# Cross-attention and a routed mixture of experts: a region per expert, tiles scattered as they are routed, deviation applied in the loop

**Profile.** The page is one execution under the profiler, slowest core; times in us unless marked ns, Lnnn a source line. Parts: engine busy times, 40 slices in busy tenths (PEclk is TensorE's granted clock), DMA queues, the critical chain, the costliest instruction groups (busy, mean ns, idle before and its releaser), DMA issues.

```text
span 133.7 us, 2292 instructions
## 1 busy us (share of the span) xinstructions
PE 109.0 (82%) x573; PEld 86.6 (65%) x573; DVE 72.2 (54%) x249; ACT 50.3 (38%) x153; POOL 63.5 (47%) x93
## 2 busy tenths in 40 slices
PE   6979989988999999992999999999999999700000
PEld 6767776986544688862678888888888888300000
DVE  0786589877880031620176666666666666500682
ACT  3328852897304110000255555555555555310000
POOL 3437503598068778720005555566666666650000
PEclk9999999999999999855699999999999999995555
DMA  4999999999999999978911444445554200005995
GB/s 106 295 318 308 323 308 282 228 315 308 315 301 355 351 287 276 331 200 222 247 62 47 129 121 136 126 139 172 155 158 135 86 0 0 0 1 153 279 332 178
DMA packets 32602, 27.03 MB, mean 202 GB/s; under 512 B 2833, under 2 KB 31565, under 8 KB 32590
## 3 DMA queue, kind: packets, MB, share of 16 engines
q1 hardware_dynamic: 30334, 22.67, 60.8%
q0 software_dynamic: 2256, 4.22, 9.2%
HBM read 17.52 MB, written 11.32 MB: 216 GB/s over the span
## 4 chain that ended last, share of the span: by engine, by line
POOL 30%; issue 24%; DMA 19%; PE 9%; DVE 8%; SPq 4%; ACT 2%; POOLq 1%; DVEq 0%; ACTq 0%
POOL results_dram L397 19%; POOL slots_dram L390 8%; DMA mem<-in_ctx_dram 5%; DMA xm_t<-results_dram 5%; DMA slots_dram<-rows,slot 4%; DMA bias_gu<-in_L_ffn_rb_dram 3%; SPq L327 2%; PE bank L667 2%; POOL rstd L354 2%; DMA results_dram<-r_out,slots_in 2%; DVE stats L811 1%; PE bank L434 1%; PE bank L655 1%; SPq L269 1%; PE bank L420 1%
## 5 line engine op out<-in xcount | busy, mean ns | idle before, releaser
L397 POOL DMA_INDIRECT results_dram<-r_out,slots_in x31 | 30.5, 985 | 31.5 <-issue 18.3
L667 PE MATMUL bank<-w_gu,slots_t 128*128 x124 | 33.0, 390 | 0.1
L1040 DVE TENSOR_TENSOR biased<-bank,bias_gu 128x256 f32<-128x256 f32 x31 | 13.2, 425 | 19.5 <-PE bank L667 19.5
L667 PEld LDWEIGHTS bank<-w_gu,slots_t 128*128 128x128 f32 x124 | 21.7, 195 | 2.3 <-issue 0.5
L390 POOL DMA_INDIRECT slots_dram<-rows,slot x16 | 15.7, 979 | 8.9 <-issue 4.6
L782 ACT ACTIVATE r_gated<-biased 128x128 f32<-128x128 f32 x31 | 9.6, 309 | 26.0 <-DVE biased L1040 26.0
L677 PE MATMUL bank<-w_d,r_yt 128*128 x62 | 18.6, 381 | 0.9 <-DVE r_yt L1058 0.9
L776 ACT COPY slots_t<-bank 128x256 f32<-128x256 f32 x31 | 11.6, 375 | 16.0 <-PE bank L655 16.0
L655 PE MATMUL bank<-ident,slots_in 128*128 128x128 f32 x62 | 12.3, 285 | 2.4 <-issue 2.4
L677 PEld LDWEIGHTS bank<-w_d,r_yt 128*128 128x128 f32 x62 | 11.6, 190 | 2.9 <-issue 1.4
L1050 DVE SCALAR_TENSOR_TENSOR r_y<-r_gated,slots_in,biased 128x128 f32<-128x128 f32 x31 | 10.9, 352 | 4.3 <-ACT r_gated L782 0.4
(11 more groups left out here) (106 smaller groups left out, 163.9 us busy)
## 6 DMA issues: line engine op xcount, KB each, us to landing
slots_dram<-empty SPq DMA_DIRECT2D x1, 3999.0 KB, 17.7
slots_in<-slots_dram SPq DMA_DIRECT2D x31, 129.0 KB, 2.3
w_gu<-in_L_ffn_rg_dram SPq DMA_DIRECT2D x8, 256.0 KB, 5.5
w_gu<-in_L_ffn_rw_dram SPq DMA_DIRECT2D x8, 256.0 KB, 5.8
w_d<-in_L_ffn_rw_dram SPq DMA_DIRECT2D x4, 512.0 KB, 5.7
xm_t<-results_dram SPq DMA_DIRECT2D x8, 256.0 KB, 4.8
bias_gu<-in_L_ffn_rgb_dram SPq DMA_DIRECT2D x2, 512.0 KB, 6.0
bias_gu<-in_L_ffn_rb_dram SPq DMA_DIRECT2D x2, 512.0 KB, 6.0
```

The lines of the kernel that those rows point to most:

```text
L397: pool.indirect_dma_start(out=results_dram[:, :], out_offset=bass.IndirectOffsetOnAxis(ap=slots_in[:, c % SLOT_RING, :].bitcast(U32)[:, D: ...
L667: mm = pe.matmul(bank[2 + c % 2][:, 0:2 * F], slots_t[:, c % 2, k, :], w_gu[:, k, bass.ds(expert[c], 1), :], start=(k == 0), stop=(k == KC ...
L1040: dve.tensor_tensor(biased[:, c % 2, :], bank[2 + c % 2][:, 0:2 * F], bias_gu[:, bass.ds(expert[c], 1), :].rearrange("p o f -> p (o f)"), ...
```

**Timings so far.**

| what | us |
|---|---|
| median of 3 runs | 136.13 (135.1 to 136.17) |
| the profiled execution's own time | 135.44 |
| span of the profiled execution | 133.7 |
| TensorE busy | 109.0 (82%) |
| VectorE busy | 72.2 (54%) |
| ScalarE busy | 50.3 (38%) |
| GpSimd busy | 63.5 (47%) |

**Computes.**

```python
x = x + xattn(layernorm(x), ctx, mask)      # softmax(q ctx^T / 16, masked) ctx
h = layernorm(x)
aff = sigmoid(h @ wa)                       # tokens x 16
p, i = top_k(aff, 2)
p = p / sum(p)
expert(h) = (gelu(h @ g + gb) * (h @ w1 + b1)) @ w2 + b2
out = h + sum(shared experts)(h) + sum over k of p[k] * expert[i[k]](h)
```

**Change tried.** The kernel is rewritten around the routing. Each expert owns a region of 1,024 rows in the DRAM buffer. A token tile is routed as soon as its affinities are known: running counts in PSUM give each pair its rank, and the tile's two scatters go out at once. Rows hold the centred values with mean and variance instead of normalised values and a share; the inverse deviation is applied where the loop adds the bias, and the share where the gathered results are added. The first 16 tiles of the loop are the first 128 rows of each expert, with fixed addresses and weights; up to 15 more tiles take their expert and first row from a table made on VectorE. The rows of an extra tile that its expert's first tile already did are moved out of bounds by `dest_x`. Weights come in pairs of experts, some behind the slots. Affinities are taken from centred rows before the deviation is known. The shared experts' gate and up products come before the loop, their down products and biases behind it.

Core of the diff:

```diff
-    NT = K * T + E - 1
+    XT = K * T - 1
+    NT = E + XT
-    GROUPS = ((0, 2), (2, 5), (5, T))
+    GROUPS = ((0, 1), (1, 2), (2, 4), (4, 6), (6, 8))
...
-            for i in range(K * T // SENT_TOGETHER):
-                sp.wait_ge(slots_sent[i], 16 * SENT_TOGETHER)
-            for c in range(SLOT_RING):
-                read_slots(c)
-            for c in range(SLOT_RING, NT):
-                o = c - SLOT_RING
-                sp.wait_ge(r_out_sent[o % OUT_RING], 16 * (o // OUT_RING + 1))
-                read_slots(c)
+            load_pair(0)
+            load_biases(0)
+            load_pair(1)
+            load_pair(2)
+            sp.wait_ge(slots_sent[T - 4], 16 * K)
+            load_pair(3)
+            def read_first(a, b):
+                for c in range(a, b):
+                    sp.dma_start(slots_in[:, c, :], slots_dram[c * N:c * N + P, :]).then_inc(slots_read[c], 16)
+            for t in range(T):
+                sp.wait_ge(slots_sent[t], 16 * K)
+            read_first(0, 4)
+            load_pair(4)
+            read_first(4, 7)
+            load_biases(1)
...
+            sp.wait_ge(extras_made, 2)
+            first_row = loaded(SP, extra_row[0:1, :], (E - 1) * N + N - P)
+            for j in range(XT):
+                sp.wait_ge(r_out_sent[j % OUT_RING], 16 * (j // OUT_RING + 1))
+                sp.dma_start(slots_in[:, j, :], slots_dram[bass.ds(first_row[j], P), :]).then_inc(slots_read[j], 16)
...
-            for t in range(T):
-                for k in range(K):
-                    pool.indirect_dma_start(
-                        out=slots_dram[:, :], out_offset=bass.IndirectOffsetOnAxis(ap=slot[:, k, t:t + 1], axis=0),
-                        in_=rows[:, k, t, :], in_offset=None).then_inc(slots_sent[(K * t + k) // SENT_TOGETHER], 16)
+            def send_rows(t):
+                pool.wait_ge(slot_made, t + 1)
+                for k in range(K):
...
+                    pool.indirect_dma_start(
+                        out=slots_dram[:, :], out_offset=bass.IndirectOffsetOnAxis(ap=slot[:, t, k:k + 1], axis=0),
+                        in_=rows[:, k, t, :], in_offset=None).then_inc(slots_sent[t], 16)
...
+            for t in range(T):
+                add_hn(t)
+            slot_deviations(0)
+            slot_deviations(1)
             for c in range(NT):
                 send_results(c)
+                if c == 1:
+                    slot_deviations(2)
...
+            def place(t):
+                dve.wait_ge(ranks_made, t + 1)
+                dve.tensor_tensor(slot_part[:, t, :, :], chosen[:, t, :, :],
+                                  bank[RANK_BANK][:, t * E:(t + 1) * E].rearrange("p (o e) -> p o e", o=1)
+                                  .broadcast_to([P, K, E]), ALU.mult).then_inc(slot_part_made, 1)
+                dve.wait_ge(slot_part_made, t + 1)
+                with nc.allow_low_precision(reason="whole numbers below 2 ** 24"):
+                    dve.tensor_reduce(slot[:, t, :], slot_part[:, t, :, :], AX.X, ALU.add).then_inc(slot_made, 1)
...
-                dve.tensor_tensor(biased[:, c % 2, :], bank[2 + c % 2][:, 0:2 * F],
-                                  bias_gu[:, bass.ds(expert[c], 1), :].rearrange("p o f -> p (o f)"),
-                                  ALU.add).then_inc(r_biased, 1)
+                dve.wait_ge(slot_rstd_made, c // RSTD_TOGETHER + 1)
+                dve.scalar_tensor_tensor(out=biased[:, c % 2, :, :],
+                                         in0=bank[R_UP_BANK[c % 2]][:, 0:2 * F].rearrange("p (h f) -> p h f", h=2),
+                                         scalar=slot_rstd[:, c:c + 1], in1=bias,
+                                         op0=ALU.mult, op1=ALU.add).then_inc(r_biased, 1)
...
+            add_shared(0)
+            add_shared(1)
+            add_shared(2)
+            add_shared(3)
+            add_picked(0)
```

More of the change, by code:

```diff
@@ L95, in xattn_moe @@
         var_eps = sb("var_eps", [P, T])
[L96 to L107, removed]
+        scale1 = sb("scale1", [P, T])
+        top = sb("top", [P, 2])
@@ new lines, in xattn_moe @@
+        extras_start = sb("extras_start", [P, E])
+        to_start = sb("to_start", [P, E])
+        to_count = sb("to_count", [P, E])
+        over = sb("over", [P, XT, E])
+        extra_expert_f = sb("extra_expert_f", [P, XT])
+        extra_expert_c = sb("extra_expert_c", [P, XT])
+        is_expert = sb("is_expert", [P, XT, E])
+        picked_count = sb("picked_count", [P, XT, E])
+        picked_start = sb("picked_start", [P, XT, E])
+        extra_count = sb("extra_count", [P, XT])
+        extra_first = sb("extra_first", [P, XT])
@@ L136, in xattn_moe @@
         wd = sb("wd", [P, SH, D])
[L138 to L154, removed]
+        y_t = sb("y_t", [P, SH, N])
+        w_gu = sb("w_gu", [P, E, 2, KC, F])
         w_d = sb("w_d", [P, E, D])
-        bias_gu = sb("bias_gu", [P, E, 2 * F])
-        slots_in = sb("slots_in", [P, SLOT_RING, D + 2])
+        bias_gu = sb("bias_gu", [P, 2, E, F])
+        slots_in = sb("slots_in", [P, SLOT_RING, ROW])
+        slot_var = sb("slot_var", [P, NT])
+        slot_rstd = sb("slot_rstd", [P, NT])
         slots_t = sb("slots_t", [P, 2, KC, P])
-        biased = sb("biased", [P, 2, 2 * F])
+        biased = sb("biased", [P, 2, 2, F])
         r_gated = sb("r_gated", [P, 2, F])
@@ L263, in logits_bank, with by_feature, by_half, loaded @@
-        def logits_bank(t):
-            return bank[2 + [a <= t < b for a, b in ROUTED_TOGETHER].index(True)]
+        block = stack.enter_context(nc.Block())
+        def by_feature(v):
+            return v.rearrange("p (q c) -> p q c", c=KC)
+        def by_half(v):
+            return v.rearrange("p (c q) -> p q c", c=KC)
+        def loaded(engine, values, most):
+            _, regs = nc.values_load_multi_w_load_instructions(
+                values, engines=(engine,), min_val=0, max_val=most,
+                skip_runtime_bounds_check_because="made on the chip as a minimum, or within the rows of its expert")
+            return regs
@@ L271, in _ @@
[L271 to L276, removed]
+            sp.dma_start(wa_sb[:, :, :], wa.rearrange("(p c) e -> p c e", c=KC)).then_inc(wa_in, 16)
@@ new lines, in turn_hc, with logits @@
+            def turn_hc(t):
+                pe.wait_ge(hc_made, t + 1)
+                if t:
+                    pe.wait_ge(best_no_made, t)
+                for c in range(KC):
+                    mm = pe.transpose(bank[HN_BANK][:, c * P:(c + 1) * P], rows[:, 0, t, c * P:(c + 1) * P],
+                                      ident[:, :])
+                mm.then_inc(hc_turned, 1)
+            def logits(t):
+                pe.wait_ge(hc_copied, t + 1)
+                for c in range(KC):
+                    mm = pe.matmul(bank[HN_BANK][:, LOGIT:LOGIT + E], hc_t[:, t % 2, c, :], wa_sb[:, c, :],
+                                   start=(c == 0), stop=(c == KC - 1))
+                mm.then_inc(logits_made, 1)
@@ new lines, in count, with ranks @@
+            def count(t):
+                pe.wait_ge(slot_part_made, t + 1)
+                for k in range(K):
+                    mm = pe.matmul(bank[RANK_BANK][:, (t + 1) * E:(T + 1) * E], ones[:, :],
+                                   chosen[:, t:t + 1, k, :].broadcast_to([P, T - t, E]),
+                                   start=False, stop=True, skip_group_check=True)
+                return mm
+            def ranks(t):
+                if t:
+                    count(t - 1)
+                pe.wait_ge(chosen_made, t + 1)
+                for k in range(K):
+                    mm = pe.matmul(bank[RANK_BANK][:, t * E:(t + 1) * E], before[:, :], chosen[:, t, k, :],
+                                   start=False, stop=True, skip_group_check=True)
+                mm.then_inc(ranks_made, 1)
@@ new lines, in _ @@
+            read_out(1)
+            score(3)
+            turn_hc(0)
+            turn_inputs(4)
+            turn_probs(2)
+            pe.wait_ge(wa_in, 16)
+            logits(0)
+            bases()
+            turn_inputs(5)
+            read_out(2)
+            pe.wait_ge(before_made, 1)
+            ranks(0)
+            turn_hc(1)
+            turn_probs(3)
+            logits(1)
+            read_out(3)
+            score(4)
+            turn_hc(2)
+            ranks(1)
+            score(5)
@@ L599, in _ @@
+            logits(2)
+            turn_probs(4)
+            turn_inputs(6)
+            read_out(4)
+            turn_inputs(7)
+            turn_probs(5)
+            turn_hc(3)
+            ranks(2)
+            score(6)
+            logits(3)
+            score(7)
+            read_out(5)
+            turn_probs(6)
+            turn_hc(4)
+            ranks(3)
+            turn_probs(7)
+            logits(4)
+            read_out(6)
             turn_hn(0)
+            turn_hc(5)
+            ranks(4)
@@ L699, in _, with down_place, shared_down, shared_bias @@
                     turn_y(s - 2)
```

(167 more changed lines are left out.)

1092 lines of the change are left out of this document (550 added, 542 removed).

**Effect.** New time over old: 1.0343, so slower.

| | before | after |
|---|---|---|
| median | 135.62 us (134.73 to 136.17, 4 runs) | 142.13 us (140.01 to 145.25, 4 runs) |
| span of the profiled execution | 133.7 us | 141.4 us |
| granted TensorE clock in it | 0.912 | 0.888 |

The ratio is 1.0343, 95% interval 1.0242 to 1.0443: the change makes the kernel slower.

A forecast was written before the change was run, and what follows sets the result against it. It took the chain of waits through sixteen scatters to bound the loop's start and TensorE the loop: 136.1 - 12 (earlier first bias add) - 2 (warm loop) + 1 (tail) = 123 us, 8 in 10 between 114 and 132 us.

The forecast's parts named there:

- when the last slot is known: Routing on VectorE: 28 us of work plus some 7 us of waits from near 6 us, ending at about 41 us.
- TensorE's work before the loop: Between last slot and loop: forecast counted two scatters, landing, slot read, first transposes and products; first bias add 53 to 54 us.
- Needing only the first weights: Before the loop: only the first experts' weights are needed, part of an earlier first bias add, a gain of 12 us.
- The loop: Routed loop, bound by TensorE: it keeps its 31 tiles and products, so its pace was left as it is.
- a loop that starts warm: First tiles of the loop: they run at half clock before the change; starting warm gains about 2 us.
- The tail: Behind the loop: down products mostly under last results and gather, eight more VectorE adds press; 1 us given back.
- The way to the other side: Routing to tail: engine-order waits, last slot at 53 us, first bias add at 66 us, 139 us; slower had chance 0.09.

**Why the prediction was wrong.**

The forecast was 123 us with 114 to 132 us around it and 0.87 for faster; the change made the kernel 3.4% slower (ratio 1.0343; medians 142.13 and 135.62 us).

**Main cause.** The routing, which the change spreads over attention tile by tile, ends 16.5 us later than the one batch before: the last slot is known at 52.9 us instead of 36.4 us. From there to the first bias add of the loop it takes 18.4 us instead of 29.7, so the gain of the later stages (11.3 us) does not make up for it, and a tail longer by 2.4 us comes on top. The lateness comes from the fixed order of each engine's work, not from the amount. Moving only two normalisations of ScalarE, one behind four copies and one behind two, with nothing else changed, brought the last slot to 46.3 us (48.7 us in a second trace of that program) and the kernel from 1.034 to 0.987 of the time before (134.79 us). In the kernel after, ScalarE stood 3.34 and 3.44 us in front of them, waiting for deviations that GpSimd computes behind scatters; TensorE then had no transposed input for 3.1 us and was granted 0.55 of its clock from 34 to 46 us, where the kernel before had full clock. The low clock is not what makes the routing late: it was 0.58 in the same stretch of a run that also moved TensorE's first shared products behind the last rank product, whose routing ended at 42.8 us.

**The step that failed: when the last slot is known.** The forecast had 28 us of VectorE work from 6 us on, and 7 us of waits, so 41 us. The work was right: from its first operation on a token tile, at 3.8 us, to 52.9 us VectorE is busy for 26.76 us. The waits were the mis-sized term: 22.3 us (49.1 less 26.76), three times the estimate. The 41 us were not out of reach: with the two normalisations moved, and TensorE's first shared products moved behind the last rank product too, the last slot was known at 42.8 us.

**The term that was missing: TensorE's work before the loop.** The forecast went from the last slot through scatters and reads to the loop, some 12 us. The eight shared gate and up products (1.88 us each at full clock) also have to be done before the loop in TensorE's order. With the routing done at 42.8 us they ran without a gap from 42.74 to 58.69 us, the first bias add came at 60.85 us instead of the 53 to 54 us forecast, and the time (134.54 us) was that of the run whose routing ended later. In the kernel before this work lay from 33.9 to 45.1 us, mostly under the scatters that the change takes out of the way. The table of extra tiles was to run beside it at no cost, and did not: with only the two normalisations moved, TensorE's shared products ended at 55.1 us and its first product of the loop waited until 57.85 us, for the table, whose last step ran at 55.72 us, and the loading of its numbers, which the program puts there.

**Needing only the first weights.** The forecast let the loop start with the weights of the first experts; that was half right. From 34 to 46 us DMA moved 54 GB/s instead of 331 GB/s, as loads are held until tiles are sent. They then stand between the slot reads: the deviations of the loop's tiles 4 to 7 started 16 us behind the last scatter, and with the adds and the normalisations moved and the reads put first the fifth tile no longer waited, but the ninth did, for 2.28 us.

**The loop.** Its pace was left as it was, and that held: 52.54 us before and 52.53 us after from the first bias add to the last result. The 2 us for a loop that starts warm were counted wrongly, as the half-clock stretch of the kernel before lies ahead of its first bias add at 66.02 us: the granted clock is 0.52 from 62 to 66 us and 1.00 from 66 to 70 us.

**The tail.** For the shared experts' down products behind the loop one microsecond was given back; it was 2.4 us (15.14 to 17.54 us from the last result's scatter to the end). With the two normalisations moved and half of the down products left out it was 16.5 us, so this half makes 1.1 us of it; the rest goes with VectorE's added adds and the gather, which no run separated.

**The way to the other side** was named: the links of a tile wait for each other in each engine's fixed order, the last slot is known at 53 us, the first bias add stays at 66 us, 139 us. It happened, the last slot to the number (52.9 us), the first bias add even later (71.33 us, and 68.08 us in the run with three VectorE operations in another form), and a chance of 0.09 was far too low for it.

**A cause that fell.** The most striking row after the change is a 128x15 minimum on VectorE that lasts 6.70 us while GpSimd adds. With GpSimd's adds moved away it took 0.17 us and the loop began at 63.85 us, but the fifth tile waited for its slots until 73.29 us and the ratio stayed at 1.036. The stall is a real wait that hid another; taking it away alone does not make the kernel faster.

**What to carry to other kernels.**

When a batch stage is spread over the tiles of another, don't forecast from busy time: list for each engine what stands in front of each routing step, and who releases it, for one early wait idles the others too. Before counting a removed wait as gain, sum the work that was hidden under it; here 15 us of shared products came into the open. A long stall at the end of a chain is worth its length only if the next-latest wait ends well before it.

**What the runs showed of the hardware.**

The same 128x15 minimum on VectorE took 0.17 us with GpSimd quiet, and much longer when it met the end of GpSimd's last scatter and the eight adds of 0.75 to 0.86 us behind it. GpSimd in the kernel after (minimum from 54.74 us, 6.70 us), then in the run with two normalisations moved (minimum from 48.20 us, 0.83 us):

```profile
54.41 0.96 POOL L431 DMA_INDIRECT slots_dram<-rows,slot  x1 [0.30 <-issue]
55.39 6.02 POOL L475 TENSOR_TENSOR acc<-acc,xc 128x256 f32<-128x256 f32 x8
...
47.87 0.96 POOL L431 DMA_INDIRECT slots_dram<-rows,slot  x1 [0.30 <-issue]
48.86 6.91 POOL L475 TENSOR_TENSOR acc<-acc,xc 128x256 f32<-128x256 f32 x8
```

By these rows the minimum ran only when the scatter and all eight adds were done in the first, and as soon as the scatter was done in the second. In the run with half of the down products left out, whose program is the same up to there, it waited through the scatter and three adds (3.08 us). So the wait can span many GpSimd instructions, and how many differs from run to run. A VectorE product with one input in PSUM took 0.73 us among the same adds, and as long without them. The Trainium skill (SBUF — State Buffer, Who interferes with whom) says that one-input VectorE operations in a two-port mode, and operations with two SBUF inputs against a GpSimd instruction that reads SBUF, contend with GpSimd, and that one SBUF input outside such a mode does not. These rows agree on which operations wait; the Trainium skill speaks there of a wait for one instruction, and here it was up to nine.

In the kernel after, TensorE's shared gate product took 1.88 us at a granted clock of 1.00 (54 to 58 us), and 3.78 us at 0.50 (62 to 66 us), after TensorE had been idle for 4.5 us. Idle time alone does not settle it: in the run with half of the down products a wait of 1.7 us among small transposes was soon followed by the same product at 3.65 us (clock 0.59 from 38 to 42 us), and one of 2.0 us behind large products by one at 1.99 us (clock 1.00 from 54 to 58 us). Two runs whose programs are the same up to the last result knew the last slot at 46.3 and 48.7 us, so a single trace of this kernel is not exact to better than 2 us.
